# Four graph layers on one core: S from H and the edge sizes alone, alpha's products split in halves, and another order of the stages

**Trace summary.** How to read it: one execution, slowest core, us unless ns; L and a number is a source line. 1 busy time by engine, 2 the same in 40 slices (tenths; PEclk the granted TensorE clock), 3 DMA queues, 4 the chain that set the end, 5 groups by cost and what they waited for, 6 DMA issues and landing times.

```text
span 987.4 us, 17817 instructions
## 1 busy us (share of the span) xinstructions
PE 944.7 (96%) x5860; PEld 849.0 (86%) x5860; DVE 724.2 (73%) x2438; ACT 607.8 (62%) x1318; POOL 515.0 (52%) x645
## 2 busy tenths in 40 slices
PE   5889999999999999999999999999999999999964
PEld 4778899899989889998988999898999989899853
DVE  5467877777787777778777777877778787777653
ACT  3446666676675667666566766656666665666642
POOL 2454545665554566555556555455655545564421
PEclk9799999999999999999999999999999999999998
DMA  6101111110011111001111101111110111100000
GB/s 247 33 12 34 33 44 44 43 45 23 21 44 43 44 44 45 12 32 44 44 44 43 44 5 41 44 44 44 44 44 1 44 44 44 33 23 12 12 11 21
DMA packets 20650, 38.73 MB, mean 39 GB/s; under 512 B 2640, under 2 KB 3152, under 8 KB 20560
## 3 DMA queue, kind: packets, MB, share of 16 engines
q1 hardware_dynamic: 20560, 37.60, 11.4%
HBM read 29.21 MB, written 8.39 MB: 38 GB/s over the span
## 4 chain that ended last, share of the span: by engine, by line
PE 91%; DVE 3%; ACT 3%; issue 2%; POOL 1%; DMA 0%; POOLq 0%; ACTq 0%; DVEq 0%
PE bank L369 86%; PE bank L402 3%; PE bank L396 2%; DVE x2tl L851 1%; ACT x2th L638 1%; ACT r L715 0%; DMA x<-in_w_l 0%; POOL x0tl L1177 0%; DVE norm_bn L834 0%; ACT x L638 0%; POOL hbl L1177 0%; ACT y L638 0%; DVE y L1125 0%; DVE w2l L851 0%; DVE y L1134 0%
## 5 line engine op out<-in xcount | busy, mean ns | idle before, releaser
L1189 POOL TENSOR_TENSOR norm_va<-norm_mv,eps_ln 128x2 f32<-128x2 f32 x128 | 25.2, 197 | 206.4 <-DVE norm_mv L841 206.4
L369 PE MATMUL bank<-y,al 128*128 128x256 f32 (+1 forms) x512 | 123.1, 383 | 8.1 <-DVE y L1125 6.2
L369 PEld LDWEIGHTS bank<-y,al 128*128 128x128 f32 x512 | 94.9, 191 | 22.3 <-DVE y L1125 7.4
L1196 POOL TENSOR_TENSOR norm_rstd<-norm_va,root 128x2 f32<-128x2 f32 x128 | 94.3, 737 | 5.5
L369 PE MATMUL bank<-w3h,x3th 128*128 128x258 f32 (+1 forms) x256 | 89.9, 351 | 2.4 <-DVE x3tl L851 1.4
L1221 POOL TENSOR_TENSOR t<-x,b_half 128x512 f32<-128x512 f32 x32 | 41.6, 1300 | 96.6 <-ACT x L638 87.7
L369 PE MATMUL bank<-w3h,x3tl 128*128 128x258 f32 (+1 forms) x256 | 86.9, 339 | 0.0
L369 PE MATMUL bank<-w3l,x3th 128*128 128x258 f32 (+1 forms) x256 | 86.7, 339 | 0.0
L638 ACT ACTIVATE x<-t,norm_shift,norm_rstd 128x256 f32<-128x256 f32 x128 | 69.6, 592 | 16.1 <-DVE norm_shift L847 14.8
L1214 POOL TENSOR_TENSOR al<-al,at 128x512 f32<-128x512 f32 x32 | 41.7, 1303 | 71.8 <-ACT al L797 71.8
L369 PE MATMUL bank<-gh,r1h 128*128 128x258 f32 x256 | 73.4, 287 | 2.4 <-DVE r1l L851 2.4
(11 more groups left out here) (170 smaller groups left out, 3268.8 us busy)
## 6 DMA issues: line engine op xcount, KB each, us to landing
xm<-in_xm SPq DMA_DIRECT2D x32, 257.0 KB, 2.7
xt<-in_xt SPq DMA_DIRECT2D x32, 256.0 KB, 3.7
at<-in_at SPq DMA_DIRECT2D x32, 256.0 KB, 3.2
out<-xo SPq DMA_DIRECT2D x32, 256.0 KB, 3.4
w_raw<-in_w SPq DMA_DIRECT2D x1, 768.0 KB, 7.8
x<-in_w_l SPq DMA_DIRECT2D x1, 512.0 KB, 3.7
r<-in_w SPq DMA_DIRECT2D x1, 512.0 KB, 5.3
xo<-in_w SPq DMA_DIRECT2D x1, 512.0 KB, 6.0
```

The source lines that it names most:

```text
L369: return nc.tensor.matmul(out, lhs, rhs, start=start, stop=stop)
L1189: g.tensor_tensor(norms[n].va[:, :], norms[n].var, eps_ln[:, :], ALU.add).then_inc(norms[n].s_va.sem, 1)
L1196: g.tensor_tensor(norms[n].rs[:, :], norms[n].var if n == HIDDEN else norms[n].va[:, :], root[:, :], ALU.pow).then_inc(norms[n].s_rs.sem, 1)
```

**Old kernel.**

- median of 3 runs: 990.92 us (988.6 to 992.14)
- profiled execution, its own time: 989.34 us
- profiled execution, span: 987.4 us, 17817 instructions
- granted TensorE clock, mean: 0.989
- busy: PE / PEld / DVE / ACT / POOL: 944.7 / 849.0 / 724.2 / 607.8 / 515.0 us
- share of the span: 96% / 86% / 73% / 62% / 52%
- chain that ended last: PE 91%, DVE 3%, ACT 3%
- 400 to 800 us: PE / DVE / ACT / POOL busy: 399.4 / 305.9 / 261.0 / 223.6 us

**Reference program.**

```python
# L1: H = (adj != 0), w = adj's first row
Dn = 1 / (H @ w)                       # node degrees (0 where H @ w is 0)
Be = 1 / H.sum(axis=1)                 # edge sizes
conv(x, W) = Dn * (H @ (Be * (H.T @ (x @ W.T)))) + b       # used twice, with one S:
#   S = Dn * H @ (Be * H.T)
# L3
e = leaky_relu(sj + si + ab)
alpha = A * exp(e)
T = alpha / (alpha.sum(-1) + 1e-12)
H = x@Wk[0] + bk[0] + (T@x)@Wk[1] + bk[1] + (T@T@x)@Wk[2] + bk[2]
```

**Change tried.** S is built from `H * be` alone, in high and low halves that ScalarE makes straight from H; the node degrees come as two more columns of that same product, and are multiplied in when S leaves PSUM (now by VectorE). Alpha's two products become high/low products of twelve float32r matmuls. Every engine's stage list has a new order and some new skews. The constants' helpers are cut into smaller functions.

```diff
 TensorE
-            def l0_dn(b): ...
-                for m in range(KN):
-                    for k in range(KN):
-                        last = mm(DN[:, m, :], ht[:, h, k, cut(m)], wcol[:, k, :], k == 0, k == KN - 1)
             def l0_dn_rows(b):
-                    last = spread(B0[:, cut(m)], dnv[:, m:m + 1])
+                    last = spread(DN_ROWS[:, cut(m)], dnv[:, m:m + 1])      # DN_ROWS = A0[:, N:2 * N]
             def l1_s(b):
-                        mm(tiles(B0)[:, m, :], ht[:, h, k, cut(m)], hbh[:, k, :], k == 0, False)
-                        last = mm(tiles(B0)[:, m, :], ht[:, h, k, cut(m)], hbl[:, k, :], False, k == KN - 1)
+                        mm(ps[:, 0:NO], ht[:, h, k, cut(m)], hbh[:, k, :], k == 0, False)
+                        last = mm(ps[:, 0:NO], ht[:, h, k, cut(m)], hbl[:, k, :], False, k == KN - 1)
             def l3_si_rows(b):
                 ready(pe, s_sji, b)
+                ready(pe, s_y2l, b)
             def l3_p2(b):
-                    last = whole_product(ps[:, 0:NO], lambda k: al[:, k, cut(m)], lambda k: y2[:, k, :], KN)
+                    last = product(ps[:, 0:NO], lambda k: (alh[:, k, cut(m)], all_[:, k, cut(m)]),
+                                   lambda k: (y2h[:, k, :], y2l[:, k, :]), KN)
             def l3_p1(b):
-                    last = whole_product(tiles(A3)[:, m, :], lambda k: al[:, k, cut(m)], lambda k: z3[:, k, :], KN)
+                    last = product(tiles(A3)[:, m, :], lambda k: (alh[:, k, cut(m)], all_[:, k, cut(m)]),
+                                   lambda k: (z3h[:, k, :], z3l[:, k, :]), KN)
             stages = [
-                (l0_dn_rows, 1), (l2_qv, 3), (l1_v, 2), (l3_si_rows, 4), (l2_agg, 3), (l3_y01, 4), (l1_s, 1),
-                (l2_w_rows, 3), (l3_p2, 4), (l0_y, 0), (l1_y, 2), (l1_sx, 1), (l3_p1, 4), (l0_az, 0), (l0_dn, 0),
-                (l3_tr, 3), (l1_r, 1), (l2_tr, 2), (l3_y2, 3),
+                (l3_si_rows, 4), (l2_agg, 3), (l1_v, 2), (l2_w_rows, 3), (l3_y01, 4), (l0_y, 0), (l3_p2, 4),
+                (l1_y, 2), (l1_sx, 1), (l0_az, 0), (l3_tr, 3), (l3_p1, 4), (l1_r, 1), (l1_s, 0), (l2_tr, 2),
+                (l3_y2, 3), (l2_qv, 2), (l0_dn_rows, 0),
             ]
 ScalarE
             def l0_hbh(b):
-                copy(hbh[:, :, :], hb[:, :, :]).then_inc(s_hbh, 1)
-            def l1_ss(b):
-                copy(ss[:, b.slot(2), :, :], tiles(B0)).then_inc(s_ss, 1)
+                    last = copy(hbh[:, k, 0:N], f(ht[:, h, k, :]), scale=f(beh[:, k:k + 1]))
+            def l0_hbl(b):
+                    last = copy(hbl[:, k, 0:N], f(ht[:, h, k, :]), scale=bel[:, k:k + 1])
+            def l0_dn_rows(b):
+                copy(dnr[:, :], DN_ROWS).then_inc(s_dnr, 1)
+            def l3_alh(b):
+                copy(alh[:, :, :], al[:, :, :]).then_inc(s_alh, 1)
+            def l3_z3h(b):
+                copy(z3h[:, :, :], z3).then_inc(s_z3h, 1)
             stages = [
-                (l3_y01, 5), (l1_ss, 2), (l2_exp, 4), (l0_split_at, 1), (l0_x1, 2), (l0_z, 1), (l1_sxh, 2),
-                (l2_x3, 4), (l0_split_x, 0), (l3_x3th, 4), (l1_x2, 3), (l1_r1, 2), (l2_x2th, 3), (l1_r1h, 2),
-                (l1_sq, 2), (l3_y2, 4), (l1_x2mh, 3), (l2_qv, 3), (l0_hbh, 1), (l3_ez, 4), (l3_exp, 4),
-                (l3_out, 5),
+                (l2_exp, 4), (l3_y01, 5), (l0_split_at, 1), (l0_x1, 2), (l0_z, 1), (l3_z3h, 5), (l0_split_x, 0),
+                (l2_x3, 4), (l1_sxh, 2), (l0_hbh, 1), (l0_hbl, 1), (l3_x3th, 4), (l1_x2, 3), (l1_x2mh, 3),
+                (l1_r1, 2), (l2_x2th, 3), (l1_r1h, 2), (l3_y2h, 4), (l1_sq, 2), (l2_qv, 3), (l3_ez, 4),
+                (l3_exp, 4), (l3_out, 5), (l0_dn_rows, 1), (l3_alh, 4),
             ]
 VectorE
+            def l0_edge_high(b):
+                v.tensor_copy(beh[:, :], be[:, :]).then_inc(s_beh.sem, 1)
+            def l0_edge_low(b):
+                low(bel[:, :], be[:, :], beh[:, :]).then_inc(s_bel.sem, 1)
             def l0_dn(b):
-                v.tensor_reduce(dn[:, :], DN, AX.X, ALU.add).then_inc(s_dn.sem, 1)
+                ready(dve, s_smm, b)
+                    last = v.tensor_reduce(dn[:, m:m + 1], ps[:, N:NO], AX.X, ALU.add)
-            def l0_hb(b):
-                    last = v.scalar_tensor_tensor(hb[:, k, :], f(ht[:, h, k, :]), be[:, k:k + 1], B0[:, 0:N],
-                                                  ALU.mult, ALU.mult)
+            def l1_ss(b):
+                    last = v.tensor_tensor(ss[:, b.slot(2), m, :], ps[:, 0:N], dnr[:, :], ALU.mult)
+            def l3_y2l(b):
+                    last = low(y2l[:, m, 0:F], ps[:, 0:F], y2h[:, m, 0:F])
             stages = [
-                (l3_leaky, 4), (l1_hidden_mean_square, 2), (row_stats, 0, 1), (l2_w, 3), (l1_hidden_var, 2),
-                (l1_hidden_var_floor, 2), (mean_var, 0, 1), (l2_max, 3), (l1_u, 2), (l2_sum_recip, 3),
-                (l3_row_sum, 4), (shift, 0, 1), (l2_softmax, 3), (l3_row_recip, 4), (l2_t, 3), (row_stats, 2, 3),
-                (mean_var, 2, 3), (l0_h, 0), (l0_edge_floor, 0), (l3_z3, 4), (l0_zl, 0), (l1_t, 2), (shift, 2, 3),
-                (row_stats, 1, 2), (l1_sxl, 1), (mean_var, 1, 2), (l3_r, 4), (l0_dn, 0), (l0_degree, 0),
-                (l0_dn_floor, 0), (shift, 1, 2), (l3_t, 4), (l3_x3tl, 3), (row_stats, 3, 4), (l0_degree_recip, 0),
-                (l0_edge_recip, 0), (l0_dn_recip, 0), (l0_r, 0), (l0_dnv, 0), (l0_t, 0), (mean_var, 3, 4),
-                (l2_x2tl, 2), (l1_r1l, 1), (l3_sji, 3), (l0_hb, 0), (l1_x2ml, 2), (l1_hidden_mean, 1),
-                (shift, 3, 4),
+                (shift, 0, 1), (l1_hidden_mean_square, 2), (l2_sum_recip, 3), (l1_hidden_var, 2), (l2_softmax, 3),
+                (l1_hidden_var_floor, 2), (l2_t, 3), (row_stats, 2, 3), (l1_u, 2), (l0_h, 0), (l3_row_sum, 4),
+                (mean_var, 2, 3), (l0_edge_floor, 0), (l0_zl, 0), (l0_edge_recip, 0), (l3_row_recip, 4),
+                (l3_z3, 4), (l0_edge_high, 0), (shift, 2, 3), (l0_edge_low, 0), (l1_t, 2), (row_stats, 1, 2),
+                (mean_var, 1, 2), (l1_sxl, 1), (l0_degree, 0), (shift, 1, 2), (l0_degree_recip, 0), (l0_r, 0),
+                (l0_t, 0), (l3_x3tl, 3), (l3_r, 4), (row_stats, 0, 0), (l3_t, 4), (mean_var, 0, 0), (l0_dn, 0),
+                (l1_x2ml, 2), (l0_dn_floor, 0), (l2_x2tl, 2), (row_stats, 3, 4), (l0_dn_recip, 0), (l3_sji, 3),
+                (l0_dnv, 0), (mean_var, 3, 4), (l1_r1l, 1), (l3_y2l, 3), (l3_leaky, 3), (shift, 3, 4), (l2_w, 2),
+                (l1_ss, 0), (l1_hidden_mean, 1), (l2_max, 2),
             ]
 GpSimd
-                g.tensor_tensor(wcol[:, :, 0:1], first, first_l, ALU.subtract)
-                g.tensor_tensor(wcol[:, :, 1:2], first, f(ath[:, s, :, 0:1]), ALU.subtract).then_inc(s_wcol, 1)
+                g.tensor_tensor(hbh[:, :, N:N + 1], first, first_l, ALU.subtract)
+                g.tensor_tensor(hbh[:, :, N + 1:NO], first, f(ath[:, s, :, 0:1]), ALU.subtract).then_inc(s_wcol, 1)
-            l0_hbl: low(hbl[:, :, :], hb[:, :, :], hbh[:, :, :]).then_inc(s_hbl, 1)
+            def l3_all(b):
+                low(all_[:, :, :], al[:, :, :], alh[:, :, :]).then_inc(s_all, 1)
+            def l3_z3l(b):
+                low(z3l[:, :, :], z3, z3h[:, :, :]).then_inc(s_z3l, 1)
```

More of the change, by code:

```diff
@@ L87, in __init__, with steps_of @@
         self.s_va, self.s_shift = steps[1], steps[-1]
-def steps_of(eng, stages, after_first=()):
+def steps_of(eng, stages, after_first):
     first, last = min(s[-1] for s in stages), max(s[-1] for s in stages)
+    for constants in after_first.get(None, ()):
+        constants()
     for t in range(first, B + last):
@@ L98, in steps_of @@
                 stage(*norm, b)
-                if b.is_first and stage in after_first:
-                    after_first[stage]()
+                if b.is_first:
+                    for constants in after_first.get(stage, ()):
+                        constants()
 def resnorm_kernel(nc, at_d, xt_d, xm_d, w_l0_d, w1_d, w2_d, wqk_d, wv2_d, w3_d, wv3_d,
@@ L148, in resnorm_kernel @@
         cnt, be0, be = sb("cnt", [P, KN]), sb("be0", [P, KN]), sb("be", [P, KN])
-        wcol = sb("wcol", [P, KN, 2], F32R)
+        beh, bel = sb("beh", [P, KN], F32R), sb("bel", [P, KN])
+        dnr = sb("dnr", [P, N])
         dn, dmax, drec = sb("dn", [P, KN]), sb("dmax", [P, KN]), sb("drec", [P, KN])
         dnv = sb("dnv", [P, KN])
-        hb = sb("hb", [P, KN, N])
-        hbh, hbl = sb("hbh", [P, KN, N], F32R), sb("hbl", [P, KN, N], F32R)
+        hbh, hbl = sb("hbh", [P, KN, NO], F32R), sb("hbl", [P, KN, NO], F32R)
         x1 = sb("x1", [P, KN, F])
@@ L180, in resnorm_kernel @@
         x3th, x3tl = sb("x3th", [P, KF, N], F32R), sb("x3tl", [P, KF, N], F32R)
-        y2 = sb("y2", [P, KN, NO])
+        y2h, y2l = sb("y2h", [P, KN, NO], F32R), sb("y2l", [P, KN, NO], F32R)
         sji = sb("sji", [P, KN, 2])
@@ L186, in resnorm_kernel @@
         al = sb("al", [P, KN, N])
+        alh, all_ = sb("alh", [P, KN, N], F32R), sb("all", [P, KN, N], F32R)
```

(178 more changed lines are left out.)

29 lines of the change are left out of this document (11 added, 18 removed).

**After the run.** Run time went down by 1.2%.

| | before | after |
|---|---|---|
| median | 989.76 us (988.31 to 992.14, 4 runs) | 978.45 us (978.15 to 979.63, 4 runs) |
| ratio | | 0.9878, 95% interval 0.9856 to 0.9901 |
| span of the profiled execution | 987.4 us | 976.6 us |
| busy PE / DVE / ACT / POOL | 944.7 / 724.2 / 607.8 / 515.0 us | 920.2 / 712.8 / 662.4 / 558.5 us |
| one turn in steady state | 28.91 us | 28.42 us |

What follows compares the result with a forecast made beforehand. The prediction took TensorE to bound the kernel: 0.8 us a batch of its work saved (26 us in all), less half a microsecond a batch lost to new waits (16 us), gave 981 us, range 961 to 1002.

Steps and rivals of the forecast that it cites:

- TensorE bounds the kernel, and every piece of its stream counts in full: Steady state: TensorE idles for nothing, is 91% of the chain of waits; its gains or losses count in all 32 batches.
- The work taken away: TensorE's stream: split alpha products, one fewer unsplit-to-split change, no degree matmuls (0.36 us); 0.8 us a batch, 26 us in all.
- 0.12 us saved, twice: Alpha's two products on TensorE: one unsplit holds it 1.54 us, twelve split matmuls 1.42 us, so 0.12 us saved each.
- a dropped change from unsplit to split matmuls: TensorE's order: the first high/low matmul after an unsplit block costs 0.20 us more; five such changes instead of six.
- splitting hardly pays by itself: Alpha's products on TensorE: splitting alone was said to bring little, 1.42 against 1.54 us for each product.
- The new waits: TensorE waiting ahead of qv, si_rows and agg in the new order: half a microsecond a batch lost, 16 us.
- VectorE's queue of 5.5 to 6 us between S and si_rows: VectorE's work between S and si_rows was put at 5.5 to 6 us, against about 5.1 us of TensorE work there.
- The multiplication by 32: Whole run: what TensorE's stream loses or gains counts in full in each of 32 batches; 26 us saved, 16 us lost.
- The way to the other side: Waits add up, 0.5 us ahead of qv, 0.6 ahead of si_rows and agg: 1001 us; slower by over 0.3%: chance 0.28.

**Why the prediction was right, and which of its terms were off.**

The forecast was 981 us (961 to 1002), faster; measured were 978.45 us. The main cause is the one it named: TensorE sets the pace, and the change takes work from its stream, more than its new waits give back. With the two savings undone in the new order (alpha's products unsplit in float32, the node degrees by four matmuls of their own) the kernel took 1004.79 us, 26.3 us more than with them. What is left of the change then, the new order and the new way to S, costs time: it is 13.9 us slower than the kernel before. A turn here is one round of the stage lists, in which each stage handles one batch.

**TensorE bounds the kernel, and every piece of its stream counts in full.** Right for the steady turns. Four 2-column matmuls added to each batch made the turn 0.41 us longer and the kernel 14.8 us (3.7 us of these behind the steady turns, at a lower granted clock); a wait taken away made the turn 0.57 us shorter and the kernel 17.4 us. ScalarE took on 54.6 us and GpSimd 43.5 us; with alpha's halves not made, and 30.7 and 82.1 us less work on the two, TensorE's waits in the steady turns were the same.

**The work taken away: predicted 0.8 us a batch, 26 us in all.** Too small. Between the kernels before and after, these stages fell by 0.55 + 0.42 = 0.97 us a turn, and undoing both savings in the new order added 1.04 us. That undoing both took 26.3 us, the 26 us of the forecast, is luck: 0.8 was multiplied by 32, where 28 steady turns at 1.04 us make 29 us. The profiled execution with both undone was 29.8 us longer than that of the kernel after; its three others, of which there is no trace, were 25.7 to 26.5 us longer, so their start and end must have taken less. The degree matmuls were priced at 0.36 us and cost 0.41 with the slower transposes behind them. The step that was mis-sized is "0.12 us saved, twice" for splitting alpha's products, with 0.20 for a dropped change from unsplit to split matmuls, 0.44 in all. In the comparison of before and after, p2, y0, sx, p1 and r together fell by 0.55 us; unsplit again in the new order, alpha's products cost 0.64 us a turn and 17.1 us of the time. I had taken the 1.54 us from one start to the next as what an unsplit product costs. But that is what shows when a split product follows, which then pays some 0.2 us itself; followed by another unsplit product it shows 1.72 us (in the kernel before, unsplit products start at 626.48, 628.20 and 629.93 us). The cost is about 1.73 us either way, against 1.44 for twelve split matmuls: 0.29 us each. So "splitting hardly pays by itself" was wrong: it is the larger half of the gain.

By the Trainium skill's page FP8 and Floating Point Precision, section TensorE Precision Notes, a true float32 matmul goes through the array in four passes. The trace is in line with that, though it shows no single passes: 1.72 us for four matmuls of 256 columns is 0.43 us each, an estimate of 0.108 us for each of four passes (granted clock 1.00, the level of 2.4 GHz, in this stretch). The split form puts three matmuls of 0.12 us in place of one such.

**The new waits: predicted 0.5 us a batch lost, 16 us.** Right in size, in part by luck, and only partly in place. The prediction named three: ahead of qv for x2tl, ahead of si_rows for y2l, ahead of agg for the copy of qv. The third is nearly all of it: 0.55 us of each turn. That TensorE loses it in full is shown by a run in which agg waits only for the copy of the bank that it overwrites: 961.01 us, 17.4 us less, and no other wait took its place. The first is 0.13 us in the kernel after; but the kernel before had such a wait too, 0.20 us between its degree rows and qv, where the prediction read TensorE as idle for nothing. The second did not come: y2l ended at 603.77 us and si_rows started at 604.21. The step behind it, VectorE's queue of 5.5 to 6 us between S and si_rows, was too long: it took 4.5 us from dn's start (599.31) to y2l's end. The prediction had given r1l 1.37 us and x2ml 1.38 us, their times in the kernel before; in the new order they took 0.66 and 0.87 us. So the new waits are 0.13 + 0.55 = 0.68 us a turn, and the net loss, with the old wait of 0.20 us gone, is 0.48.

**The multiplication by 32.** Work and waits came to 0.49 us a turn in steady state, where the prediction had 0.8 - 0.5 = 0.3. Times 32 this would be 15.6 us. The profiled spans differ by 10.8: only 28 turns ran at the steady pace (13.6 us), and the drain behind them became 2.8 us longer. That the sum still came within 3 us of the measured time is in part two errors that cancel: too small a gain per turn (9.6 us in 32 turns instead of 15.6), and every batch counted as a steady turn with nothing lost in the drain (15.6 us instead of 10.8).

**The way to the other side.** It asked for 1.1 us of waits in each batch against 0.8 us saved. They came to 0.48 net against 0.97 saved.

**Open.** What the 2.8 us lost in the drain are made of stays open. There TensorE waits for x on ScalarE (three times, 5.3 us in all) and once 3.4 us for z3l on GpSimd. With alpha's products unsplit z3l is not made, and the end still took 92.5 us against 92.9.

**What to carry to other kernels.**

On a kernel that one engine's in-order stream bounds, price a stage by the start-to-start times of the stage and of its neighbours, in two orders if the trace has them: a change of matmul type is partly paid by the stage behind. Then look for handovers that a long stage used to hide and that the new order lays bare, and let each stage wait only for the half or bank that it needs. Here TensorE waited for both banks of qv to be copied, though it overwrites only the first; waiting for that one was worth 17.4 us, more than the whole change of work and order (11.3 us).

**What the runs showed of the hardware.**

VectorE's instructions with two operands in SBUF (the on-chip memory) stretch when GpSimd is at work. One trace shows it alone: the same small instruction, norm_shift, takes 0.15 us in three of its four places of a turn and 1.27 us in the fourth, where a GpSimd instruction of 1.30 us has just started. Both end together, at 611.75 and 611.74 us. From VectorE's and GpSimd's timelines of the kernel after:

```profile
610.48 1.27 DVE L878 SCALAR_TENSOR_TENSOR norm_shift<-norm_mv,norm_rstd 128x2 f32<-128x2 f32 x1
610.44 1.30 POOL L1238 TENSOR_TENSOR all<-al,alh 128x512 fp32r<-128x512 f32 x1
```

With alpha's products unsplit, GpSimd does not make `all`, and no norm_shift is stretched. Over 400 to 800 us, its ns are given as least/median/most, for the kernel after and for that one:

```profile
L878 DVE SCALAR_TENSOR_TENSOR norm_shift<-norm_mv,norm_rstd x56: 147/151/1276, 407.5 to 793.3; 128x2 f32<-128x2 f32 x56
L862 DVE SCALAR_TENSOR_TENSOR norm_shift<-norm_mv,norm_rstd x55: 149/151/163, 401.1 to 795.8; 128x2 f32<-128x2 f32 x55
```

The new order moved such overlaps. In the kernel before, GpSimd's half of r1l ran at the same time as VectorE's; in the kernel after it had ended first. Groups by line and shape of the kernel after, over 400 to 800 us (busy us, mean ns):

```profile
L878 DVE SCALAR_TENSOR_TENSOR norm_shift<-norm_mv,norm_rstd 128x2 f32<-128x2 f32 x56 | 24.1, 431 | 0.0
...
L1106 DVE SCALAR_TENSOR_TENSOR x2ml<-x,xm,x2mh 128x256 fp32r<-128x256 f32 x30 | 13.0, 476 | 0.0
...
L1141 DVE SCALAR_TENSOR_TENSOR qv<-qv,aw,x 128x256 f32<-128x256 f32 x28 | 12.3, 482 | 0.0
...
L882 DVE TENSOR_TENSOR r1l<-r,r1h 128x512 fp32r<-128x512 f32 x14 | 9.2, 656 | 0.0
```

The kernel before, in the same view:

```profile
L1086 DVE SCALAR_TENSOR_TENSOR qv<-qv,aw,x 128x256 f32<-128x256 f32 x28 | 25.6, 952 | 0.0
...
L1051 DVE SCALAR_TENSOR_TENSOR x2ml<-x,xm,x2mh 128x256 fp32r<-128x256 f32 x28 | 19.3, 728 | 0.0
L851 DVE TENSOR_TENSOR r1l<-r,r1h 128x512 fp32r<-128x512 f32 x14 | 19.1, 1367 | 4.8 <-ACT r1h L638 4.8
...
L847 DVE SCALAR_TENSOR_TENSOR norm_shift<-norm_mv,norm_rstd 128x2 f32<-128x2 f32 x55 | 13.1, 239 | 0.0
```

qv, x2ml and r1l fell from 952 to 482, from 728 to 476 and from 1367 to 656 ns: 29.5 us less in this stretch. Two others rose, norm_shift from 239 to 431 ns and al (128x512) from 691 to 992 ns: 15.2 us more. The balance is how VectorE does more instructions in slightly less busy time. By the Trainium skill's page SBUF — State Buffer, section Who interferes with whom, a VectorE instruction with two SBUF inputs contends with a GpSimd instruction that reads SBUF, as its second input comes through a read interface that the two engines share. The same section calls the hold on the shared ports "an exclusive lock". The trace agrees with both: the stretched norm_shift ends within 0.01 us of the GpSimd instruction. A duration read from a trace thus holds for the neighbours that it had there, and can be shorter or longer in another order.
